# Front stage: 24 value tiles copied out on VectorE with the bias added there, and the first feed-forward tiles placed inside the last decoded piece

## The edit

In groups 1 to 3, every odd value tile (24 of 64) is copied out by VectorE, which adds the bias from a table broadcast to 128 partitions; those tiles have six matmuls and not seven, and each of the three groups has one more matmul that makes the broadcast, copied to SBUF by ScalarE. ScalarE's program has now a value tile behind each of the six candidates of a piece, the first included, and skips the odd ones of groups 1 to 3. VectorE's program puts its value tiles behind the second, fourth and sixth selection: in the selections of piece m, the odd ones of tiles 12+6m to 17+6m. The first three feed-forward tiles stand, on ScalarE, between the high parts of the last two pieces and, on VectorE, behind the second, fourth and sixth selection of the last piece. Ahead of its first gate tile TensorE waits for the last value tile to be copied out. The bias rows and the value weights of groups 1 to 3 move one piece earlier on VectorE and GpSimd; the wait for the value stores moves from ScalarE to GpSimd.

```diff
@@ -187,6 +191,17 @@
 
             return down[0:1, 3, :] if q == 0 else xtb[q - 1][0:1, :]
 
+        def on_vector(n):
+
+            return n >= T and n % 2 == 1
+
+        def wait_value(eng, n):
+
+            if on_vector(n):
+                eng.wait_ge(vout_dve, (n - T) // 2 + 1)
+            else:
+                eng.wait_ge(vout_done, n + 1 if n < T else T + (n - T) // 2 + 1)
+
         def candidate(m, j, cols):
             return cand[:, m % 2, j - 1, 0:cols] if j else chosen[:, m % 3, 0:cols]
 
...
@@ -258,6 +273,13 @@
                 if q >= 2:
                     act.wait_ge(val_done, T * (q - 1))
                 act.activation(vb[0:1, q % 2, :], bias_row(q), ACT.Copy).then_inc(vbhi_done, 1)
+
+            def value_bias_rows(q):
+
+                act.wait_ge(vbb_done, q)
+                if q >= 3:
+                    act.wait_ge(vout_dve, T // 2 * (q - 2))
+                act.activation(v_bias[q % 2][:, :], xtb[q - 1][:, :], ACT.Copy).then_inc(vbias_done, 1)
 
             def values(n):
 
...
@@ -285,10 +307,6 @@
 
                 m = ISIZE[i]
                 act.wait_ge(gate_done, c * IT + i + 1)
-
-                if c == 0 and i == 0:
-                    for k in range(4):
-                        act.wait_ge(v_stored[k], 16 * NV // 4)
                 if c or i >= 2:
                     act.wait_ge(h_done, c * IT + i - 1)
                 act.activation(sg[0:m, i % 2, :], gate[i % 2][0:m, :], ACT.Silu).then_inc(silu_done, 1)
...
@@ -313,32 +331,35 @@
             upper(3)
             done = 6
             act.wait_ge(dlut_done, 1)
-            for m, (off, cols) in enumerate(PIECES):
+
+            def upper_weights(m):
+                off, cols = PIECES[m]
+                act.wait_ge(sel_done, 7 * (m + 1))
+                act.activation(w_hi[:, off:off + cols], candidate(m, 0, cols), ACT.Copy).then_inc(whi_done, 1)
+
+            for m in range(len(PIECES)):
                 for j in range(ACT_CANDS):
                     candidate_of(m, j)
-                    if j:
-                        if done in (8, 22, 38):
-                            value_weights((8, 22, 38).index(done) + 1)
-                        if done in (9, 25, 41):
-                            value_bias((9, 25, 41).index(done) + 1)
-                        if done == NV:
-                            continue
+                    if done in (8, 22, 38):
+                        value_weights((8, 22, 38).index(done) + 1)
+                    if done in (9, 25, 41):
+                        value_bias((9, 25, 41).index(done) + 1)
+                    if done in (17, 33, 49):
+                        value_bias_rows(done // T)
+                    if done == NV:
+                        continue
+                    if not on_vector(done):
                         values(done)
-                        done += 1
-                if m:
-                    off, cols = PIECES[m - 1]
-                    act.wait_ge(sel_done, 7 * m)
-                    act.activation(w_hi[:, off:off + cols], candidate(m - 1, 0, cols),
-                                   ACT.Copy).then_inc(whi_done, 1)
-            off, cols = PIECES[-1]
-            act.wait_ge(sel_done, 7 * len(PIECES))
-            act.activation(w_hi[:, off:off + cols], candidate(len(PIECES) - 1, 0, cols),
-                           ACT.Copy).then_inc(whi_done, 1)
-            for n in range(done, NV):
-                values(n)
-            for c in range(G):
-                for i in range(IT):
-                    hidden(c, i)
+                    done += 1
+                if m == len(PIECES) - 1:
+                    upper_weights(m - 1)
+                    for i in range(3):
+                        hidden(0, i)
+                    upper_weights(m)
+                elif m:
+                    upper_weights(m - 1)
+            for n in range(3, G * IT):
+                hidden(n // IT, n % IT)
 
         @block.gpsimd
         def _(pool):
...
@@ -437,6 +463,17 @@
                 dve.wait_ge(vbhi_done, q + 1)
                 dve.tensor_tensor(vb[32:33, q % 2, :], bias_row(q), vb[0:1, q % 2, :].bitcast(F32),
                                   ALU.subtract).then_inc(vb_done, 1)
+
+            def values(n):
+
+                wait_value_product(n)
+                dve.tensor_tensor(v_out[:, n % 4, :], down[:, n % 4, :], v_bias[n // T % 2][:, :],
+                                  ALU.add).then_inc(vout_dve, 1)
+
+            def wait_value_product(n):
+                dve.wait_ge(val_done, n + 1)
+                dve.wait_ge(vbias_done, n // T)
+                dve.wait_ge(v_stored[n % 4], 16 * (n // 4))
 
             def bits(m):
 
...
@@ -488,9 +525,11 @@
             for m, (off, cols) in enumerate(PIECES):
                 if m + 1 < len(PIECES):
                     bits(m + 1)
-                if m in (1, 4, 7):
+                if m in (0, 3, 6):
                     value_bias(m // 3 + 1)
 
+                after = 6 + ACT_CANDS * (m + 1)
+                mine = [k for k in range(after, min(after + ACT_CANDS, NV)) if on_vector(k)]
                 n = 7 * m
                 for b, step in ((1, 1), (2, 2), (3, 4)):
                     for j in range(0, LUT // 2, 2 * step):
...
@@ -505,10 +544,14 @@
                         dve.copy_predicated(candidate(m, j, cols), bit[:, m % 2, b, 0:cols],
                                             candidate(m, j + step, cols)).then_inc(sel_done, 1)
                         n += 1
-            for c in range(G):
-                for i in range(IT):
-                    hidden(c, i)
-                add_down(c)
+                        if mine and (n - 7 * m) % 2 == 0:
+                            values(mine.pop(0))
+                        if m == len(PIECES) - 1 and (n - 7 * m) % 2 == 0:
+                            hidden(0, (n - 7 * m) // 2 - 1)
+            for n in range(3, G * IT):
+                hidden(n // IT, n % IT)
+                if n % IT == IT - 1:
+                    add_down(n // IT)
 
         @block.tensor
         def _(pe):
...
@@ -529,7 +572,7 @@
                 if t == 0:
                     pe.wait_ge(wvlo_done, q + 1)
                 if n >= 4:
-                    pe.wait_ge(vout_done, n - 3)
+                    wait_value(pe, n - 4)
                 r = slice(t * P, (t + 1) * P)
                 o = down[:, n % 4, :]
                 if n == 3:
...
@@ -537,9 +580,17 @@
                 for kt in range(KT):
                     pe.matmul(o, xt_hi[:, kt, r], wv_hi[:, q % 2, kt, :], start=(kt == 0), stop=False)
                     pe.matmul(o, xt_hi[:, kt, r], wv_lo[:, q % 2, kt, :], start=False, stop=False)
-                    pe.matmul(o, xt_lo[:, kt, r], wv_hi[:, q % 2, kt, :], start=False, stop=False)
+                    last = pe.matmul(o, xt_lo[:, kt, r], wv_hi[:, q % 2, kt, :], start=False,
+                                     stop=(on_vector(n) and kt == KT - 1))
+                if on_vector(n):
+                    last.then_inc(val_done, 1)
+                    return
                 if t == 0:
                     pe.wait_ge(vb_done, q + 1)
+                    if q:
+
+                        pe.matmul(xtb[q - 1][:, :], ones_v[:, :], vb[:, q % 2, :], start=True,
+                                  stop=True).then_inc(vbb_done, 1)
                 pe.matmul(o, ones_v[:, :], vb[:, q % 2, :], start=False, stop=True).then_inc(val_done, 1)
 
             def bias_rows(q):
...
@@ -579,7 +630,8 @@
 
                 pe.wait_ge(wlo_done, 8 + -(-(i + 1) * 4 // IT))
                 if c == 0 and i == 0:
-                    pe.wait_ge(vout_done, NV)
+                    for n in range(NV - 4, NV):
+                        wait_value(pe, n)
                 pe.wait_ge(hlo_done, c * IT + i + 1)
                 for t in range(TG):
                     o = down[:, t, 0:D]
...
@@ -597,6 +649,9 @@
 
                     if i % (IT // 2) == 0:
                         pe.wait_ge(wlo_done, 4 if i == 0 else 8)
+                    if c == 0 and i == 0:
+
+                        wait_value(pe, NV - 1)
 
                     if c or i >= 2:
                         pe.wait_ge(h_done, c * IT + i - 1)
```

More of the change, by code:

```diff
@@ L121, in front_block @@
         vb = sb("f_vb", [P, 2, VW], F32R)
+        v_bias = [zeros, sb("f_v_bias", [P, VW])]
         with nc.sbuf_tensor("f_raw_v", [P, 4, KT * DH + 3], F32) as raw_v, \
@@ L160, in front_block @@
         vout_done = sem("f_vout_done")
+        vout_dve = sem("f_vout_dve")
+        vbb_done = sem("f_vbb_done")
+        vbias_done = sem("f_vbias_done")
         v_stored = [sem(f"f_v_stored{i}") for i in range(4)]
@@ L214, in store_values @@
                 q, t = n // T, n % T
-                sp.wait_ge(vout_done, n + 1)
+                wait_value(sp, n)
                 sp.dma_start(v_scr[t, :, q * VW:(q + 1) * VW], v_out[:, n % 4, :]).then_inc(v_stored[n % 4], 16)
@@ L359, in value_weights, with lower_weights @@
```

(19 more changed lines are left out.)

## What the kernel has to compute

```python
xn = layernorm(x)
v = einsum('bpd,hde->bphe', xn, W_V) + b_V          # 16 heads of 128
def ghost(x, idx, lut):                              # weights decoded from a table
    return einsum('bsh,oh->bso', x, lut[idx])
h = silu(ghost(xn, gate_idx, lut)) * ghost(xn, up_idx, lut)   # 688 wide
x = x + attention(xn, v, ...) + ghost(h, down_idx, lut)
...
# second block: a gated attention and a squared-relu feed-forward of width 640
```

## The kernel as it stood

| what | value |
|---|---|
| measured time, median of 3 runs (lowest to highest) | 1255.0 us (1254.68 to 1255.99) |
| the profiled execution: its own time, its span | 1251.14 us, 1249.4 us |
| busy over the span: PE, DVE, ACT, POOL | 94%, 78%, 77%, 75% |
| front block: value tiles and decoding, last value matmul starts | 129.90 us |
| front block: feed-forward | from 130.12 us |

### One profiled run, no edit

One profiled execution on the slowest core, in us unless ns is written; L12 is line 12 of the kernel. 1 busy time (PEld: TensorE's weight loads), 2 busy tenths in 40 slices (PEclk: granted clock), 3 DMA queues, 4 the chain that ended last, 5 costly groups with the idle time before them and its releaser, 6 DMA issues. The chain is left out here.

```text
span 1249.4 us, 21007 instructions
## 1 busy us (share of the span) xinstructions
PE 1173.8 (94%) x6434; PEld 981.8 (79%) x6434; DVE 975.6 (78%) x2082; ACT 959.2 (77%) x2036; POOL 932.1 (75%) x941
## 2 busy tenths in 40 slices
PE   6999899769999999999999999999999999857998
PEld 4778788648888888888888888888888888635788
DVE  6777322258999999999989999999999999558665
ACT  3788523158999999999999999999999999935432
POOL 1544422378999999999999999999999999617211
PEclk9999999879999999999999999999999999978879
DMA  6444200101101011010110101101011001030001
GB/s 226 152 174 158 94 1 1 29 1 51 31 22 35 18 51 31 22 35 18 51 30 23 35 18 52 30 23 35 18 51 31 22 23 35 1 106 0 2 17 51
DMA packets 56205, 56.36 MB, mean 45 GB/s; under 512 B 2976, under 2 KB 44320, under 8 KB 56096
## 3 DMA queue, kind: packets, MB, share of 16 engines
q1 hardware_dynamic: 55280, 54.42, 13.7%
q10 hardware_dynamic: 816, 0.60, 0.2%
HBM read 36.14 MB, written 18.87 MB: 44 GB/s over the span
## 5 line engine op out<-in xcount | busy, mean ns | idle before, releaser
L983 POOL TENSOR_TENSOR a_g<-a_g,a_e 128x128 f32<-128x128 f32 (+7 forms) x256 | 362.2, 1432 | 5.4 <-ACT a_e L856 2.7
L1043 DVE CUSTOM_DVE_ANT_0 a_e<-a_scores,a_g 128x128 f32<-128x128 f32 (+7 forms) x256 | 189.8, 756 | 27.5 <-issue 13.4
L1072 DVE SCALAR_TENSOR_TENSOR a_rot_b<-a_bank,a_bias,a_sin 64x512 f32<-64x512 f32 x256 | 192.0, 750 | 3.7
L856 ACT ACTIVATE a_e<-a_e,a_nmax 128x128 f32<-128x128 f32 (+7 forms) x256 | 192.3, 778 | 0.0
L865 ACT ACTIVATE a_e<-a_g 128x128 f32<-128x128 f32 (+7 forms) x256 | 176.1, 688 | 13.0 <-POOL a_g L983 12.9
L1008 POOL TENSOR_TENSOR a_qk_lo<-a_rot_a,a_qk_hi 128x512 fp32r<-128x512 f32 x128 | 179.1, 1405 | 0.1
L1194 PE MATMUL a_bank<-ident,a_g 128*128 128x128 f32 x1152 | 169.6, 274 | 10.0 <-POOL a_g L983 4.0
L847 ACT ACTIVATE a_g<-a_scores 128x128 f32<-128x128 f32 (+7 forms) x256 | 162.7, 651 | 17.7 <-PE a_scores L79 13.9
L998 POOL TENSOR_TENSOR a_rot_a<-a_rot_a,a_rot_b 128x512 f32<-128x512 f32 x128 | 165.3, 1291 | 11.8 <-DVE a_rot_b L1072 11.7
L1194 PEld LDWEIGHTS a_bank<-ident,a_g 128*128 128x128 f32 x1152 | 136.1, 141 | 23.9 <-POOL a_g L983 8.6
L77 PE MATMUL a_scores<-a_qk_hi 128*128 128x512 f32 (+3 forms) x384 | 144.4, 376 | 6.3 <-DVE a_top L1043 4.2
(11 more groups left out here) (232 smaller groups left out, 3067.7 us busy)
## 6 DMA issues: line engine op xcount, KB each, us to landing
v_scr<-f_v_out SPq DMA_DIRECT2D x64, 256.0 KB, 2.4
a_v<-v_scr SPq DMA_DIRECT2D x32, 512.0 KB, 4.1
a_raw<-in_w_qkv SPq DMA_DIRECT2D x16, 385.5 KB, 3.3
acc<-in_x SPq DMA_DIRECT2D x4, 512.0 KB, 7.3
a_raw_o<-in_w_o SPq DMA_DIRECT2D x16, 128.0 KB, 2.0
out<-acc SPq DMA_DIRECT2D x8, 256.0 KB, 2.2
f_raw_v<-in_w_qkv SPq DMA_DIRECT2D x3, 518.0 KB, 4.6
f_idx<-in_idx SPq DMA_DIRECT2D x2, 688.0 KB, 10.3
```

The source lines that it names most:

```text
L856: act.activation(r, r, ACT.Exp, bias=nmax[:, w.batch, t:t + 1], scale=1.0).then_inc(exp_done, 1)
L983: pool.tensor_tensor(a, a, e[:, t % 4, 0:(t + 1) * P], ALU.mult).then_inc(mult_done, 1)
L1043: dve.tensor_tensor_reduce(e[:, j % 4, 0:(j + 1) * P], scores[j % 2][:, score_columns(j)], g[:, j % 4, 0:(j + 1) * P], SCALE, 0.0, ALU.mul ...
L1072: last = dve.scalar_tensor_tensor(out=rot_b[b:b + 64, m % 2, :], in0=ps[a:a + 64, :], scalar=bias[a:a + 64, mat:mat + 1], in1=sin[a:a + 64 ...
```

## Timing with the edit

Change in run time: +0.93%.

The changed kernel took 1265.08 us (median of 4 runs, 1263.62 to 1267.37) against 1255.16 us before (4 runs, 1254.68 to 1255.99): a ratio of 1.0093, 95% interval 1.0066 to 1.0120. The forecast was 1260.0 us in a range of 1254.0 to 1264.5: the direction held, the size was 5.0 us (from 1255.0) where 9.9 came.

A forecast was written before the change was run, and what follows sets the result against it. TensorE was taken to bound the value tiles, then VectorE's leftover decoding to delay f_h. The third gate tile moves from near 139 to near 144 us, 5 us later through to the end: 1260.0 us, range 1254.0 to 1264.5.

The forecast's parts named there:

- The value tiles end 4.7 us earlier, as 21 matmuls of 0.22 us go: TensorE sets the pace during the value tiles; the last value product ends 4.7 us earlier, near 125.6 instead of 130.3.
- VectorE has 3.5 us of 10 to spare, and three copies of 0.69 us a piece fit: In 100 to 110 us VectorE has 3.5 us to spare; its three value copies a piece, 2.1 us, just fit.
- the stretches (2.75 us for a selection of 0.55): Stretched VectorE selections between the last value copy and the third gate tile add another 2 to 3 us.
- What VectorE has left behind the last copy takes 13.2 us, with rounding, SiLU and stretched selections some 17.7 us until the third gate tile: From 126.3 us, VectorE's remaining decoding takes 13.2 us, to 139.5; with the additions, the third gate starts near 144.
- From the third gate tile on TensorE is the limit and the shift stays: TensorE is the limit from the third gate tile in both kernels, so its 5 us delay stays to the end.
- The way to the other side, 1249 us with f_h ready at the third gate tile,: Decoding runs ahead, winning 4.7 us and part of the 3.3 us wait: 1249 us; faster by over 0.2% had chance 0.15.

## Review

### Why the prediction had the direction and half of the size

The main cause is the sixth value tile a piece in ScalarE's program. It uses the value tiles up while two of twelve pieces are still to be decoded. The first feed-forward product (f_h), without which TensorE cannot start its third gate tile, stands behind that decoding in VectorE's and ScalarE's programs and comes late: TensorE's wait for it grew from 3.3 to 11.6 us. With the first feed-forward tiles put behind the last piece instead of inside it, the wait was 16.0 us. Four kernels that all have the first feed-forward tiles inside the last piece show it, as medians and as ratios to the kernel before:

| | five values a piece | six values a piece | the sixth costs |
|---|---|---|---|
| all copied by ScalarE | 1247.04 us, 0.9936 | 1257.88 us, 1.0027 | 10.8 us |
| 24 copied by VectorE, bias added there | 1253.86 us, 0.9993 | 1265.08 us, 1.0093 | 11.2 us |
| the copies on VectorE cost | 6.8 us | 7.2 us | |

No two intervals of the ratios that stand beside or above each other overlap. The medians give each part nearly the same cost whether the other is there or not; the four traces, one execution of each kernel, do not. There the attention stage starts at 235.1 and 242.4 us with all copies on ScalarE (five and six values a piece) and at 239.2 and 250.2 us with 24 on VectorE: the sixth value costs 7.3 or 11.0 us, the copies 4.1 or 7.8. Whether the two parts make each other dearer stays open; that the sixth value costs more than the copies is so in both. The kernels with five values a piece also prepare the value weights and bias rows of groups 1 to 3 a piece later, which was not tried apart. From the kernel before to the changed one the steps are: first tiles inside the last piece alone (with the new wait ahead of the first gate tile and the store wait on GpSimd) -0.64%, the sixth value tile a piece +0.91%, VectorE's copies +0.66%.

- **The value tiles end 4.7 us earlier, as 21 matmuls of 0.22 us go: wrong, and this is the step that failed.** The matmuls went, but the last value matmul started at 131.06 and not at 129.90 us. TensorE waited 1.4 us for a tile that VectorE had not copied out and 1.5 and 2.5 us for the bias row that VectorE prepares behind its selections; another 0.9 us went by ahead of the first gate tile, for the last copy. With all copies back on ScalarE and nothing else changed, only the wait of the start (1.8 us) and 0.8 us ahead of the gate were left, and the first gate tile started at 128.97 and not 132.34 us, though 21 more matmuls stood ahead of it.
- **VectorE has 3.5 us of 10 to spare, and three copies of 0.69 us a piece fit: the average fits, the order does not.** In the changed kernel VectorE stood idle for 7.9 us in the middle of piece 0, for a bias table, and 11.1 us in eight waits for value products, with the next selections and masks behind them in its program. In other stretches it was the limit, 9.80 of 10 us busy. One pair of selections took 5.19 us, from 67.85 on, beside 4.9 us of GpSimd work that began at 67.79; with GpSimd's bias additions left out, and 2.2 us of its work still beside the pair, it took 3.00 us. The Trainium skill, "SBUF — State Buffer", section "SBUF: two separate sides", says that GpSimd and a VectorE operation with two SBUF inputs, where the GpSimd operation reads SBUF, take one port pair by an exclusive lock for the whole instruction; by that rule a selection that comes second waits until GpSimd's operation has ended. The trace agrees, as the pair ended 0.4 us behind GpSimd's second operation, at 73.04 against 72.63 us. The prediction knew the stretches (2.75 us for a selection of 0.55) but charged them to the end alone.
- **What VectorE has left behind the last copy takes 13.2 us, with rounding, SiLU and stretched selections some 17.7 us until the third gate tile: right in sum and order, the terms in part by luck.** From 132.2 us (the last copy ends) to 149.77 it was 17.6 us, and the order of it, three selections, two whole pieces and two selections, is the trace's. But VectorE's queue took 15.3 us, as a whole piece took it 6.3 us (134.03 to 140.38) and not 5.2: the last pieces are 384 columns wide and not 344, and their four masks took 2.0 us. Of the stretched selections, for which 2 to 3 us were put aside, none came there: the longest of the nineteen took 0.89 us.
- **From the third gate tile on TensorE is the limit and the shift stays: right in kind, 1.3 us short.** The shift of 10.6 us at that tile was 11.9 us at the next stage. Behind the 11.6 us wait the granted clock was 0.61 in 140 to 150 us and 0.71 in 150 to 160, and the third and fourth pairs of tiles took 5.3 and 3.2 us where before they took 4.4 and 2.8.
- **The first feed-forward tiles inside the last piece** were not priced on their own. They are the part of the change that pays: with five values a piece and all copies on ScalarE they brought the kernel to 1247.04 us, ratio 0.9936. In that trace the third gate tile no longer waits, the granted clock is 1.00 from 130 to 160 us where it was 0.94 before, and the attention stage starts 3.2 us earlier; the medians differ by 6.6 us, and the other 3.4 are not explained.
- **The way to the other side, 1249 us with f_h ready at the third gate tile,** did not occur; it needs decoding to keep up, which it does with five values a piece and not with six. Even so, with five values a piece and 24 copies on VectorE, the kernel took 1253.86 us.

So the prediction saw the queue behind the last value tile and took the gain ahead of it as given. The last copy ended at 132.2 us where 126.3 was forecast. These 5.9 us stand again at the third gate tile (149.8 against 144), and they are about the 5.1 us between the forecast and the measured time.

### What to carry to other kernels

When one engine's in-order program serves two jobs, each instruction of one waits for the inputs of the other: count where in the program a copy stands and what it waits for, and not only whether the busy time fits. When two streams share engines and the next stage needs both, balance them to end together: here one more value tile a piece ended one stream two pieces early and cost 11 us by the medians, 7 to 11 by the traces. Matmuls taken away are a gain only if whoever empties their buffers is never late.

### What the runs showed of the hardware

A wait costs TensorE more than its length when a slow clock follows, and that was not the same in each execution. Behind a wait of 2.54 us the timeline of the changed kernel has a stretch at the lower of the two clock levels (1.2 GHz of 2.4): matmuls 0.43 us apart where 0.23 is normal, some 1.6 us lost over nine of them:

```profile
106.64 0.50 PE L592 MATMUL f_up<-f_vb,f_ones_v 128*128 128x512 f32 x1 [2.54 <-DVE f_vb L464]
...
108.60 0.63 PE L583 MATMUL f_down<-f_wv_hi,xt_lo 128*128 128x512 f32 x1
109.03 0.63 PE L581 MATMUL f_down<-f_wv_hi,xt_hi 128*128 128x512 f32 x1
```

With the first feed-forward tiles put behind the last piece the same stretch has the same 2.54 us of idle time and a granted clock of 1.00 on both sides. In the kernel before, a wait of 2.34 us at 38.8 us was followed by 0.83 in 40 to 50 us; in the changed one it was 1.78 us and the clock stayed at 1.00. This may be part of why the runs of one kernel spread by 4 to 10 us here; no run tested it.
